# Loading the edge loop's indices, q rows and masks for two blocks with each DMA

### Which function is being tuned?

```python
def _transformer_conv(x, edge_index, Wq, bq, Wk, bk, Wv, bv, Ws, bs):
    N = x.shape[0]
    src, dst = (edge_index[0], edge_index[1])
    q = (x @ Wq.T + bq).reshape(N, H, C)
    k = (x @ Wk.T + bk).reshape(N, H, C)
    v = (x @ Wv.T + bv).reshape(N, H, C)
    logits = (q[dst] * k[src]).sum(-1) * (1.0 / np.sqrt(C).astype(np.float32))
    m = jax.ops.segment_max(logits, dst, num_segments=N)
    e = jnp.exp(logits - m[dst])
    denom = jax.ops.segment_sum(e, dst, num_segments=N)
    alpha = e / (denom[dst] + 1e-16)
    msg = v[src] * alpha[..., None]
    out = jax.ops.segment_sum(msg, dst, num_segments=N).reshape(N, HC)
    return out + x @ Ws.T + bs
...
h = jax.nn.relu(_transformer_conv(x, edge_index, Wq1, bq1, Wk1, bk1, Wv1, bv1, Ws1, bs1))
h = jax.nn.relu(_transformer_conv(h, edge_index, Wq2, bq2, Wk2, bk2, Wv2, bv2, Ws2, bs2))
```

### Which lines change?

One DMA now brings the indices of two neighbouring blocks, one their q rows, and one per stream their masks. The two blocks share one semaphore for each of the three, and SP's wait ahead of the DMAs is the one that the second block of the pair had.

```diff
-        ix_in = [edge_sem(f"ix_in{u}") for u in range(UNROLL)]
+        ix_in = [edge_sem(f"ix_in{v}") for v in range(UNROLL // 2)]
...
-        q_in = [edge_sem(f"q_in{u}") for u in range(UNROLL)]
-        mask_in = [edge_sem(f"mask_in{u}") for u in range(UNROLL)]
+        q_in = [edge_sem(f"q_in{v}") for v in range(UNROLL // 2)]
+        mask_in = [edge_sem(f"mask_in{v}") for v in range(UNROLL // 2)]
...
-                        for u in range(U):
-                            b = U * i + u
-                            wait_past(sp, kq_turned, b - U + 1)
-                            wait_past(sp, gaps_ready, b - U + 1)
-                            sp.dma_start(ix[:, u, :], d["src"][b - BLOCKS * layer]).then_inc(ix_in[u], 16)
-                            sp.dma_start(qz[:, u, :, :], qz_blocks[b - BLOCKS * layer]).then_inc(q_in[u], 16)
+                        for v in range(U // 2):
+                            b = U * i + 2 * v
+                            pair = slice(2 * v, 2 * v + 2)
+                            these = bass.ds(b - BLOCKS * layer, 2)
+                            wait_past(sp, kq_turned, b + 1 - U + 1)
+                            wait_past(sp, gaps_ready, b + 1 - U + 1)
+                            sp.dma_start(ix[:, pair, :], d["src"][these].rearrange("b p n -> p b n")).then_inc(ix_in[v], 16)
+                            sp.dma_start(qz[:, pair, :, :],
+                                         qz_blocks[these].rearrange("b p j x -> p b j x")).then_inc(q_in[v], 16)
                             for s in range(STREAMS):
-                                sp.dma_start(mask[HC * s:HC * (s + 1), u, :, :].rearrange("p m c -> p (m c)"),
-                                             mask_t[s, b - BLOCKS * layer].partition_broadcast(HC)).then_inc(mask_in[u], 16)
+                                sp.dma_start(mask[HC * s:HC * (s + 1), pair, :, :].rearrange("p b m c -> p (b m c)"),
+                                             mask_t[s, these].rearrange("b x -> (b x)").partition_broadcast(HC)).then_inc(mask_in[v], 16)
...
-                            pool.wait_ge(ix_in[u], 16 * i + 16)
+                            pool.wait_ge(ix_in[u // 2], 16 * i + 16)
...
-                        pe.wait_ge(q_in[u], 16 * i + 16)
+                        pe.wait_ge(q_in[u // 2], 16 * i + 16)
...
-                        dve.wait_ge(mask_in[u], 32 * i + 32)
+                        dve.wait_ge(mask_in[u // 2], 32 * i + 32)
```

### What does the profiler show before the change?

How to read it: one execution, slowest core, us unless ns; L and a number is a source line. 1 busy time by engine, 2 the same in 40 slices (tenths; PEclk the granted TensorE clock), 3 DMA queues, 4 the chain that set the end, 5 groups by cost and what they waited for, 6 DMA issues and landing times. The chain is left out here.

```text
span 3586.4 us, 47557 instructions
## 1 busy us (share of the span) xinstructions
PE 2470.6 (69%) x13243; PEld 2120.5 (59%) x13243; DVE 2396.9 (67%) x3615; ACT 1117.9 (31%) x2130; POOL 1938.3 (54%) x1958
## 2 busy tenths in 40 slices
PE   1536666666566655266656566666589999999999
PEld 1425555555455544255545454555479989989998
DVE  3347777777777864387777777877655656556565
ACT  6301111111111111011111111111156656666666
POOL 6567777777777747677777777777410000000000
PEclk9756666666666655566666656666589999999999
DMA  9334444444454423344445454544300000000000
GB/s 377 129 96 134 123 132 131 126 131 124 127 129 128 129 66 81 88 137 138 128 128 138 129 137 131 142 133 135 91 17 11 13 25 11 13 24 1 21 11 11
DMA packets 394170, 356.45 MB, mean 99 GB/s; under 512 B 88694, under 2 KB 327436, under 8 KB 394080
## 3 DMA queue, kind: packets, MB, share of 16 engines
q1 hardware_dynamic: 221360, 168.40, 15.6%
q0 software_dynamic: 62896, 125.63, 14.4%
q10 hardware_dynamic: 109824, 61.36, 5.6%
HBM read 246.90 MB, written 108.30 MB: 99 GB/s over the span
## 5 line engine op out<-in xcount | busy, mean ns | idle before, releaser
L542 POOL DMA_INDIRECT kv<-kv_table,ix x1664 | 1673.5, 1006 | 530.9 <-issue 493.4
L553 PE MATMUL kT<-identity,kv 128*128 128x128 f32 x832 | 360.1, 434 | 916.8 <-DMA kv<-kv_table,ix 916.8
L649 ACT ACTIVATE ex<-gap 128x1024 f32<-128x1024 f32 x208 | 219.8, 1057 | 1742.1 <-DVE gap L625 1741.8
L553 PEld LDWEIGHTS kT<-identity,kv 128*128 128x128 f32 x832 | 182.6, 219 | 940.0 <-DMA kv<-kv_table,ix 686.6
L603 DVE TENSOR_TENSOR_SCAN held_q<-mask,held_q,qT 128x512 f32<-128x512 bf16 x208 | 265.9, 1278 | 485.9 <-PE qT L554 484.8
L1323 DVE TENSOR_TENSOR hid_lo_x<-full_x,hid_hi_x 128x448 fp32r<-128x448 f32 x448 | 276.0, 622 | 261.3 <-ACT hid_hi_x L1209 254.7
L1209 ACT ACTIVATE full_x<-psH_x,offset_x,scale_x 128x448 f32<-128x448 f32 x448 | 331.6, 740 | 285.2 <-PE psH_x L1064 285.1
L560 PE MATMUL logit<-kq,head_sum 128*128 128x512 f32 x416 | 389.9, 1040 | 2.6 <-DVE gap L625 2.6
L1013 POOL DMA_DIRECT2D x_x<-in_x x7 | 6.8, 971 | 631.4 <-DVE total_x L1367 631.4
L554 PE MATMUL qT<-identity,qz 128*128 128x128 f32 x832 | 346.5, 417 | 0.0
L577 PE MATMUL restT<-pick,top 128*128 128x8 f32 x1664 | 337.5, 275 | 0.0
(11 more groups left out here) (209 smaller groups left out, 5240.1 us busy)
## 6 DMA issues: line engine op xcount, KB each, us to landing
running_sums<-rows ACTq DMA_DIRECT2D x208, 288.0 KB, 4.5
qz<-q_at_starts SPq DMA_DIRECT2D x208, 256.0 KB, 3.2
mask<-masks SPq DMA_DIRECT2D x416, 128.0 KB, 3.8
q_at_starts<-zeros SPq DMA_DIRECT2D x16, 1664.0 KB, 18.7
kv<-kv_table,ix POOLq DMA_INDIRECT x1664
x_sb<-in_x SPq DMA_DIRECT2D x1, 6272.0 KB, 27.6
kv_table<-proj SPq DMA_DIRECT2D x14, 448.0 KB, 3.2
x_x<-in_x POOLq DMA_DIRECT2D x7, 896.0 KB, 5.8
```

What stands on the lines that cost most here:

```text
L542: pool.indirect_dma_start(kv[:, u, j, 2 * HC * s:2 * HC * (s + 1)], None, kv_t, bass.IndirectOffsetOnAxis(ix[:, u, n:n + 1], 0)).then_inc( ...
L553: pe.transpose(kT[u % 2][:, P * j:P * (j + 1)], kv[:, u, j, 0::2], identity[:, :])
```

### How fast was the old version?

| | |
|---|---|
| device time, median of 3 runs (lowest, highest) | 3950.41 us (3943.72, 3952.69) |
| span of the profiled execution (its own device time is not on the page) | 3586.4 us |
| busy over the span: TensorE, VectorE, GpSimd, ScalarE | 69%, 67%, 54%, 31% |
| from 200 to 1200 us: TensorE, VectorE, GpSimd busy | 621.29, 760.67, 767.43 us |
| from 200 to 1200 us: granted TensorE clock, DMA share | 0.65, 0.47 |
| gathers (L542), count, busy, mean of one | 1664, 1673.5 us, 1006 ns |
| idle time of GpSimd before gathers, of it issue | 530.9 us, 493.4 us |

### Faster or slower?

Run time went up by 4.2%.

With the change the kernel takes 4114.38 us (median of 4 runs, 4111.81 to 4118.82), against 3947.06 us before: slower, ratio 1.0425, 95% interval 1.0406 to 1.0444, or 167 us. The prediction had the direction right and the size far too large.

What follows compares the result with a forecast made beforehand. GpSimd's gathers were taken to set the pace; a loop of 26.8 us per pair instead of 21.0, over 100 pairs, adds 580 us, taken as 550: 3950 + 550 = 4500 us, range 4390 to 4600.

Steps and rivals of the forecast that it cites:

- the stall and its loop: GpSimd's gathers stall once per pair, as the next pair's load waits for the previous block's gap subtraction; 580 us in all.
- the lead of the indices: SP's index load at 1025.68 us serves gathers at about 1033.9, so indices are loaded 8.2 us ahead.
- the landing of the gathers: From the end of a block's gathers to TensorE's kT transpose: 5.8 and 6.6 us, taken as 6.2.
- the prediction's loop: From one pair's load to the next: 2.5 + 10.5 + 6.2 + 7.4 + 0.2, 26.8 us instead of 21.0.
- the slack: Index lead of 8.2 us less about 2.5 for landing: some 5.7 us, against 10.5 us of delay.
- the period before: Before the change, eight GpSimd gathers follow each other with only the issue gap: 10.5 us per block, 21.0 per two.
- The way to the other side: If gather landing shrank enough to keep the lead, 0.2 us less per block, about 3910 us; chance of faster 0.02.
- The estimate of 2.5 us from index load to gather: Indices land perhaps 2.5 us after SP's load, bounded above by the 3.2 us of the larger q load.

### Why was the prediction right in kind and wrong in size?

**The main cause.** The merged load of a pair waits until the second block's slot is free. For the first block that is one block later than before, and its 4 KB of source indices then land after GpSimd is ready to gather. GpSimd's wait for the index DMA went from 24.5 to 306.6 us. With this later wait alone, and the DMAs left at one block each, the kernel took 4120 us, as slow as the whole change at 4114 (before: 3947). With all DMAs merged but the indices let out of that wait, it took 3923. So it is the wait, and of what it delays, the indices; for q rows and masks that come a block later no cost shows.

**Right: the stall and its loop.** The prediction said that the gathers would stall once per pair, in a loop from load to load through the gathers, the transposes and the gap subtraction of the block before. In the trace after, the first gather of a pair sits idle beyond the 0.30 us issue gap in 102 of the 104 pairs (5.17 us in the pair loaded at 996.88, 1.76 in the next one). The profile puts that down to the index DMA in 59 of them; 42 others, at 1.5 to 3.1 us, stand under "issue". With the wait moved one block later still the index DMA is named in all 104 pairs, and the kernel took 4757 us.

**Wrong: the lead of the indices and the landing of the gathers.** The prediction said that a load at 1025.68 us serves gathers at about 1033.9, a lead of 8.2 us, and that 6.2 us pass from the last gather of a block to its transpose. Both came from one misreading: it took the gather at 1012.62 for the first of a block, because TensorE's transposes were named as its releaser. Its idle time was 0.30 us, the plain issue gap, so that label marked no wait. Counted in eights from the first gather of the loop, the blocks begin elsewhere. In the timeline of the kernel before, first profile, these are first gathers of three blocks:

```profile
1016.67 1.42 POOL L542 DMA_INDIRECT kv<-kv_table,ix  x1 [0.30 <-issue]
...
1027.19 0.95 POOL L542 DMA_INDIRECT kv<-kv_table,ix  x1 [0.30 <-issue]
...
1037.23 0.95 POOL L542 DMA_INDIRECT kv<-kv_table,ix  x1 [0.30 <-issue]
```

The load at 1025.68 serves the block that begins at 1037.23: its lead is 11.6 us, not 8.2. The block that begins at 1016.67 ends its last gather at 1026.88, and the transpose at 1029.72 is its own: 2.8 us, not 6.6. The one before it (last gather ending at 1016.37, transpose at 1018.08) took 1.7. Over the 76 blocks between 400 and 1200 us of that profile the mean is 2.3 us, and the mean lead 11.4. With 2.3 in place of 6.2 the prediction's loop is 26.8 - 3.9 = 22.9 us per pair, against 21.0, and 100 pairs make 190 us: 4140, close to the 4114 measured. Less 2.5 us for landing, the slack was some 9 us, just short of the delay of one block, 10.5 us, and not half of it. The kernel after shows the boundary beyond doubt, since there the first gather of a pair is the one that waits for indices, and from the eighth to the transpose it is 1.6 us.

**Wrong too: the period before.** The prediction took 10.5 us per block, with GpSimd never idle, from a profile that spans 3586.4 us, though the table beside it gave 3950. In a second profile of the same kernel, which spans 3945.9 us, a block takes 12.0 us and GpSimd idles 798.9 us ahead of gathers instead of 530.9. The timed kernels hold pauses of several engines that the first profile lacks. Before the change the two profiles differ by 24.0 - 21.0 = 3.0 us per pair. With it, pairs of about 22.8 us from load to load, close to the corrected loop of 22.9, alternate with pairs of about 28.4 that hold a pause; half the difference, 2.8 us per pair, is an estimate of their cost. So the pauses nearly drop out of the step: measured, it is 25.6 - 24.0 = 1.6 us per pair, or 167 us over 104 pairs, and the corrected terms of the faster profile give 1.9. That the predicted loop of 26.8 us lies near the 25.6 measured is luck: the 3.9 us too many for the landing stand in for pauses that the sum left out, and the 21.0 it was set against left them out as well.

**The way to the other side.** The prediction said that halving SP's DMAs could bring some 40 us if the ring kept its lead. Something like it was seen once the lead was given back: 0.67% less than before (26 us) with merged DMAs and early indices, while early indices without merging gave 0.06%, nothing clear of its interval. It would have been small beside the stall in any case. In the change itself the gathers did get shorter (mean 1031 to 998 ns), but the run with the later wait alone and unmerged DMAs shows most of this too (1010 ns), and with merged DMAs and early indices the mean was 1028 again. So the gain did not come by shorter gathers; what it came by stays open.

**On landing.** The estimate of 2.5 us from index load to gather was good: with the change 2.8 us in the pair loaded at 996.88 and 2.65 in the next, and 2.5 and 2.6 in two pairs of the run with the wait one block later still. The Trainium skill, "DMA: Bandwidth & Descriptors", section "Anatomy of one DMA — SWDGE (gpsimd) path", gives about 2.0 us of fixed cost for a DMA on GpSimd's path, most of it the receipt for the last write. These loads go by SP's queue, and their 2.5 to 2.8 us are somewhat more, but of that order.

### What carries over to other kernels?

Merging the loads of two slots of a ring makes the first wait for the slot of the second, so a four-slot ring loses one block of lead; before doing it, compare the present lead, less the landing, with one block's period, and give the small load that everything hangs on (indices) its own, earlier wait. Lead and latency are only right if each instruction is put down to the right round: count instructions from the loop's start, and trust a releaser's label only where there is idle time to release. And set a profile's span against the timed runs before taking a period from it.

### What did the runs show that was not expected?

In the timed kernels several engines stand still together for some microseconds. In the kernel before, in the profile that agrees with its timed runs (timeline), TensorE has nothing recorded from 1005.87 to 1014.18 us, and ScalarE, VectorE and GpSimd resume between 1013.35 and 1014.31:

```profile
1005.03 0.84 PE L566 MATMUL vT<-identity,kv 128*128 128x128 f32 x4
...
1013.35 0.60 ACT L657 ACTIVATE rows<-outT 128x512 f32<-128x512 f32 x1 [11.60 <-remote]
1013.45 1.28 DVE L603 TENSOR_TENSOR_SCAN held_q<-mask,held_q,qT 128x512 f32<-128x512 bf16 x1 [9.82 <-remote]
...
1014.31 0.95 POOL L542 DMA_INDIRECT kv<-kv_table,ix  x1 [3.54 <-issue]
```

"remote" names a releaser that the profile doesn't show. From 1012 to 1014 us the DMA engines moved nothing either (share 0.00). SP's own issues were stretched in the same stretch, q rows 3.5 us after the indices instead of 0.5, and the issue of the two mask loads took 2.16 us in place of 1.16. In the kernel with the change such a pause comes, from 400 to 1200 us, once in four blocks, which is one turn of the loop, as its body holds four: pairs of 22.4 to 23.8 us alternate with pairs of 27.9 to 29.0. The first profile, which spans 3586.4 us, has no wait ended by "remote", and that fits its shorter span; nor has GpSimd one in the run with the wait moved one block later still (ScalarE has, 269.1 us), where each index issue between 400 and 1200 us took 376 to 377 ns. What causes the pauses was not tried and stays open. Both kernels compared here have them, by the estimates above at 3.0 and 2.8 us per pair; no run took them out of one kernel alone.
